# A fused second batch norm, its shift on GpSimd, and all chunk normalisations on ScalarE

### What does this kernel compute?

```python
x = x + _L0_conv_ref(_gn(x), negative_dict)
x = x + _L1_conv_ref(_gn(x), w_dw, w_pw, g1, b1, m1, v1, g2, b2, m2, v2)
# L0: every pixel is compared with 512 dictionary rows
sim = einsum('bchw,nc->bnhw', f_norm, d_norm); dist = (1.0 - sim) * 0.5
out = x * (1 - replace_map) + negative_dict[argmin(dist)] * replace_map   # replace_map: min(dist) < 0.625
# L1: signs of inputs and of weights
out = depthwise 3x3(sign(x), sign(w_dw)); out = batchnorm(out, g1, b1, m1, v1)
out = pointwise(sign(out), sign(w_pw));   out = batchnorm(out, g2, b2, m2, v2)
def batchnorm(y, g, b, m, v):
    inv = g * lax.rsqrt(v + EPS)
    return y * inv[None, :, None, None] + (b - m * inv)[None, :, None, None]
```

### What does the change do?

Four blocks of eight had their float32 chunks normalised by ScalarE and four by VectorE; now ScalarE does all eight. The second batch norm was a ScalarE instruction on the product in PSUM, followed by VectorE's addition to `X`. Now VectorE does `product * scale + X` in one instruction, and GpSimd adds the norm's shift to `X` beforehand, after the signs of that part of `X` are taken, once for each of the 16 units of a picture, in steps 8 to 21.

```diff
-NORMED_BY_ACT = (0, 1, NB - 2, NB - 1)
...
+            def add_bias(q, half, i):
+
+                u, k = i // KC, i % KC
+                r0, r1 = rows_of(u)
+                pool.wait_ge(sign_ok, q * CS + i + 1)
+                xv = X[:, half, k].rearrange("p (h r w) -> p h (r w)", h=2, w=W)[:, :, r0 * W:r1 * W]
+                pool.tensor_scalar(xv, xv, bn_b[:, 1, k:k + 1], 1.0, ALU.add,
+                                   ALU.mult).then_inc(bias_ok, 1)
...
                     if before:
                         for i in UNITS.get(s + 1, []):
                             pack(p - 1, i)
+                        for i in UNITS.get(s, []):
+                            add_bias(p - 1, 1 - half, i)
                     if match and b + 1 < NB:
                         if t == NT - 2:
                             add_squares(p, b + 1, 1)
...
+            pool.wait_ge(dve_setup, 3)
...
-            def second_norm(q, u, m):
-
-                n = m % KC
-                act.wait_ge(pw_ok, q * 2 * CS + (2 * KC * u + m + 1))
-                a.activation(pwp[m % 2][:], pwp[m % 2][:], ACT.Identity, bias=bn_b[:, 1, n:n + 1],
-                             scale=bn_i[:, 1, n:n + 1]).then_inc(y_ok, 1)
...
-                    if before:
-                        for u, m in products_of(s - 1):
-                            second_norm(q, u, m)
                     if match and b + 1 < NB:
-                        if b + 1 in NORMED_BY_ACT:
-                            norm_chunk(p, half, b + 1, t)
+                        norm_chunk(p, half, b + 1, t)
                         high(p, half, b + 1, t)
...
-            def norm_chunk(p, half, b, k):
-
-
-                at_least(dve, lo_ok, cnt(p, b, KC, max(k - 1, 0)))
-                v.tensor_scalar(g_ring[:, k % 2], X[:, half, k, px(b)], gm[:, k:k + 1],
-                                aff_g[:, 0, k:k + 1], ALU.subtract, ALU.mult).then_inc(g_ok, 1)
...
             def finish(q, half, u, m):
 
-                dve.wait_ge(y_ok, q * 2 * CS + (2 * KC * u + m + 1))
-                xv = X[:, half, m % KC, px(u + m // KC * NU)]
-                v.tensor_tensor(xv, pwp[m % 2][:], xv, ALU.add).then_inc(out_ok, 1)
+                n = m % KC
+                wait_all(dve, (pw_ok, q * 2 * CS + (2 * KC * u + m + 1)),
+                              (bias_ok, q * CS + (KC * u + n + 1)))
+                xv = X[:, half, n, px(u + m // KC * NU)]
+                v.scalar_tensor_tensor(xv, pwp[m % 2][:], bn_i[:, 1, n:n + 1], xv, ALU.mult,
+                                       ALU.add).then_inc(out_ok, 1)
...
-                    if match and b + 1 < NB and b + 1 not in NORMED_BY_ACT:
-                        norm_chunk(p, half, b + 1, t)
```

More of the change, by code:

```diff
@@ L247, in conv_net @@
         pw_ok = sem("pw_ok")
-        y_ok = sem("y_ok")
+        bias_ok = sem("bias_ok")
         out_ok = sem("out_ok")
@@ L383, in gather, with period @@
                                             ).then_inc(gathered[s], 16)
-            def period(p, before, match, more):
+            def period(p, half, before, match, more):
                 for s in range(STEPS):
@@ L414, in _ @@
                 add_squares(0, 0, k)
-            period(0, False, True, True)
+            pool.wait_ge(dve_setup, 3)
+            period(0, 0, False, True, True)
             for pair in range(NI // 2 - 1):
                 p = pair * 2 + 1
[L418 to L421, removed]
+                period(p, 1, True, True, True)
+                period(p + 1, 0, True, True, True)
+            period(NI - 1, 1, True, True, False)
+            period(NI, 0, True, False, False)
         @block.scalar
```

### Where does the old version spend its time?

How to read it: one execution, slowest core, us unless ns; L and a number is a source line. 1 busy time by engine, 2 the same in 40 slices (tenths; PEclk the granted TensorE clock), 3 DMA queues, 4 the chain that set the end, 5 groups by cost and what they waited for, 6 DMA issues and landing times.

```text
span 3185.0 us, 44338 instructions
## 1 busy us (share of the span) xinstructions
PE 2768.6 (87%) x14448; PEld 1349.1 (42%) x14448; DVE 2690.6 (84%) x5739; ACT 2449.0 (77%) x3618; POOL 1951.9 (61%) x1934
## 2 busy tenths in 40 slices
PE   3789889798998989989898898989889898897978
PEld 1344444344444444444444443444444444443433
DVE  6998879888898888888988898888888889898764
ACT  4568788687886878788687886978778687886867
POOL 3766576665666656576665766656566665766642
PEclk9999999899999999999999999999999999999989
DMA  7214425234252443515335252443515335252232
GB/s 252 66 54 142 156 86 193 73 133 159 93 192 60 172 128 104 193 47 198 100 133 163 89 193 73 158 134 104 197 43 185 119 119 172 79 194 86 82 105 106
DMA packets 180151, 408.72 MB, mean 128 GB/s; under 512 B 15041, under 2 KB 15041, under 8 KB 179906
## 3 DMA queue, kind: packets, MB, share of 16 engines
q1 hardware_dynamic: 138962, 271.64, 25.0%
q0 software_dynamic: 40960, 134.25, 14.0%
HBM read 271.62 MB, written 135.27 MB: 128 GB/s over the span
## 4 chain that ended last, share of the span: by engine, by line
POOL 23%; PE 22%; DVE 20%; issue 15%; ACT 12%; DMA 8%; SPq 0%; POOLq 0%; DVEq 0%; ACTq 0%
PE dwp L927 7%; POOL rows L381 6%; DMA out<-X 6%; POOL sq_sum L351 6%; POOL plane L372 5%; POOL g_lo L358 5%; PE pwp L943 4%; ACT halves L495 3%; DVE X L744 3%; DVE back L736 3%; DVE bn L642 3%; PE sim L885 2%; PE sim L887 2%; PE sim L886 2%; DVE tops L709 2%
## 5 line engine op out<-in xcount | busy, mean ns | idle before, releaser
L358 POOL TENSOR_TENSOR g_lo<-g_ring,g_hi 128x512 f16<-128x512 f32 x512 | 598.5, 1174 | 813.7 <-DVE g_ring L694 468.7
L885 PE MATMUL sim<-dT_hi,g_hi 128*128 128x512 f16 x2048 | 792.1, 387 | 53.2 <-POOL g_lo L358 40.5
L886 PE MATMUL sim<-dT_lo,g_hi 128*128 128x512 f16 x2048 | 791.5, 386 | 0.0
L887 PE MATMUL sim<-dT_hi,g_lo 128*128 128x512 f16 x2048 | 791.2, 386 | 0.0
L927 PE MATMUL dwp<-plane,diag 128*128 128x512 bf16 x2304 | 568.6, 396 | 88.1 <-POOL plane L372 83.4
L381 POOL DMA_INDIRECT rows<-table,row_at x512 | 490.6, 958 | 238.3 <-issue 110.6
L478 ACT ACTIVATE g_sel<-X,aff 128x512 f32<-128x512 f32 x512 | 411.3, 803 | 194.9 <-DVE back L736 194.9
L709 DVE MAX8 tops<-sim 128x8 f32<-128x512 f32 x512 | 355.0, 693 | 225.1 <-PE sim L887 225.0
L943 PE MATMUL pwp<-mid,pw 128*128 128x512 fp8e4 x2048 | 484.1, 379 | 17.7 <-DVE X L759 9.2
L515 ACT ACTIVATE pwp<-pwp,bn_b,bn_i 128x512 f32<-128x512 f32 x512 | 376.3, 744 | 93.2 <-PE pwp L943 71.6
L736 DVE COPY_PREDICATED back<-misc,g_sel 128x512 f32<-128x512 int32 x512 | 355.2, 694 | 89.8 <-PE back L912 73.4
(11 more groups left out here) (98 smaller groups left out, 3449.6 us busy)
## 6 DMA issues: line engine op xcount, KB each, us to landing
X<-in_x SPq DMA_DIRECT2D x96, 1024.0 KB, 6.4
out<-X SPq DMA_DIRECT2D x96, 1024.0 KB, 4.2
X<-in_x SPq DMA_DIRECT2D x64, 512.0 KB, 4.5
out<-X SPq DMA_DIRECT2D x64, 512.0 KB, 5.3
rows<-table,row_at POOLq DMA_INDIRECT x512, 3.8
rows<-in_L_conv_negative_dict SPq DMA_DIRECT2D x1, 1024.0 KB, 5.9
X<-in_L_conv_w_pw SPq DMA_DIRECT2D x1, 1024.0 KB, 7.8
bnv<-in_L_conv_g SPq DMA_DIRECT2D x2, 2.0 KB, 6.2
```

The costliest lines, as they stand in the source:

```text
L358: pool.tensor_tensor(g_lo[:, b % 2, k], g_ring[:, k % 2], g_hi[:, b % 2, k], ALU.subtract).then_inc(lo_ok, 1)
L885: t_.matmul(sim[t % 2][:], g_hi[:, s, k, px_t], dT_hi[:, k], start=(k == 0), stop=False)
L886: t_.matmul(sim[t % 2][:], g_hi[:, s, k, px_t], dT_lo[:, k], start=False, stop=False)
L887: last = t_.matmul(sim[t % 2][:], g_lo[:, s, k, px_t], dT_hi[:, k], start=False, stop=(k == KC - 1))
```

### How fast was the old version?

| what | value |
|---|---|
| median of three runs | 3181.5 us |
| profiled execution, its own time | 3186.8 us |
| span of the profile | 3185.0 us |
| TensorE matmul busy | 2768.6 us (87%) |
| VectorE busy | 2690.6 us (84%) |
| ScalarE busy | 2449.0 us (77%) |
| GpSimd busy | 1951.9 us (61%) |
| mean DMA rate | 128 GB/s |

### What did the forecast say?

TensorE was taken to set the pace over most of a picture, with engines waiting for each other in order around its turn; 3181.5 - 40 - 16 + 6 gave about 3130 us, range 3070 to 3192 us, 8 times in 10.

### Did it help?

New time over old: 1.0063, so slower.

Over 20 runs of each the changed kernel took 3203.9 us and the kernel before 3182.0 us: a ratio of 1.0063, with a 95% interval of 1.0047 to 1.0079. The change made the kernel slower by 0.6%.

A forecast was written before the change was run, and what follows sets the result against it.

The forecast's parts named there:

- three terms of its sum: Off 3181.5 us: 40 us for chunks off VectorE, 16 us for the last add's path; plus 6 us for GpSimd's additions.
- 56 us of gains: The gain side: 40 us from chunks taken off VectorE and 16 us from the last add straight behind its product.
- The full stretch: Most of a picture: TensorE busy 23.63 of 24 us between 1072 and 1096 us, so relieving another engine gains nothing.
- the charge of 0.4 us per picture: Where GpSimd's packing is already late, as at the full stretch's start, the additions cost 6 us in all.
- this way to slower: Additions delay GpSimd's low halves and packings; TensorE waits: 3255 us, or 3215 with a third through; slower in all 0.14.
- The size of an addition: One GpSimd addition of 1024 elements takes an estimated 1.0 us, 256 us in all, nearly all hidden in its waits.
- The held chunk normalisation: Before TensorE's full stretch, VectorE's 4.54 us chunk delays its similarity search; removal gains 2.5 us per picture, 40 us.
- The gain at the end of a picture: Last products, stores and next loads: add without a 0.74 us ScalarE step between gains 1 us per picture, 16 us.

### Why was the prediction wrong?

The forecast was 3130 us, a range of 3070 to 3192 us and a chance of 0.75 for faster. Measured were 3203.9 us, slower by 0.6%. All three terms of its sum missed. It booked 56 us of gains; without the additions (and so without the second norm's shift) the kernel was 15 us faster than before (3166.9 against 3182.0 us; 21 us by the ratio to the kernel before of the same occasion). It booked 6 us for the additions; they cost 37 us.

**The main cause of the measured outcome** is the place of the new additions in GpSimd's order. GpSimd packs the planes that TensorE's depthwise products need, and behind a block's last step a packing follows the squares and the gather of the dictionary rows. An addition in that step pushes it back by 1.1 us, past the moment at which TensorE wants it, three times in a picture. There the packing came 11.31 us after the one before it instead of 10.24 us, and TensorE stood idle for 0.46 us. Without the additions the kernel took 3166.9 us, with the same additions moved one or two steps later 3168.2 us, and with plain writes of the same length in their place 3205.9 us. So 36 us hang on where the additions stand in GpSimd's order, and not on what they compute. With only the three at the block ends moved, the kernel took 3186.6 us, and TensorE's waits for packings fell from 76 to 31 (95.0 to 76.2 us): these 17 us are the half that comes from those waits. The other half shows as VectorE's wait for the next picture's loads, 53.6 us against 26.8 us with more additions moved. Of the transfers ahead of these loads one store lands after 8.0 us instead of 6.6; how the place of the remaining additions brings that about is open.

**The full stretch.** The prediction said that TensorE is full in the middle of a picture, so that relief there is worth nothing, and that the additions disappear in GpSimd's waits. The first half held. The second failed, and with it the charge of 0.4 us per picture, 6 us in all. The measured charge was 37 us, 2.5 us for each of 15 pictures (a picture takes 193.8 us with the additions and 191.3 us without). The waits of GpSimd are real (in the kernel before, its low halves alone had 813.7 us of idle time before them), but they do not lie between the gather and the packing behind it, where the line is tight. The sum of a stretch's idle time was taken for slack at each of its points. The prediction had named this way to slower, at 3215 us if a third of the additions' time came through, with a chance of 0.14 for slower in all. That 3215 lies near 3203.9 is in part luck: it set 85 us of cost against 50 us of gain, and measured were 37 us against 15.

**The size of an addition** was estimated at 1.0 us from two short copies, and measured at 1.12 us for 1024 elements. This was near enough. The GPSIMD Engine Reference of the Trainium skill, in its section "Elementwise — side-by-side cycle accounting", has 1.03 cycles for an element in its simplest bodies (those with its k at most 2), which at 1.2 GHz gives an estimate of 0.86 ns. Here 128 elements more cost 0.10 us (1118 ns for 1024, 1221 ns for 1152), about 0.80 ns for each, so the trace is near it and a little below.

**The held chunk normalisation.** The prediction took the 4.54 us instruction on VectorE for the cause of open time at the start of the packings, and expected 2.5 us per picture from its removal, 40 us. Set against the kernel before, nothing of that came in a steady picture (one behind the first and ahead of the last): with the chunks on ScalarE and no additions it takes 191.3 us, against 191.4 us before. In the kernel before TensorE waited in that place for GpSimd's packing, which stands behind four gathers and a low half:

```profile
1214.38 4.02 PE L927 MATMUL dwp<-plane,diag 128*128 128x512 bf16 x9 [3.82 <-POOL plane L372]
```

VectorE's hold, from 1211.31 to 1215.85 us, ran beside that wait. After the change `sq_lo`, the instruction in which VectorE takes the low half of the sums of squares, was held there for up to 7.5 us instead. But the chunks are not worth nothing. With the additions in place, putting them back on VectorE made the kernel 36 us slower (3239.8 against 3203.9 us), 2.2 us in each picture and 7.9 us at the start. That is near the 40 us of the prediction, under another condition: there the additions lengthened the line in which GpSimd's low halves wait for these chunks. What the chunks are worth without the additions, no run shows by itself.

**The gain at the end of a picture.** The prediction counted 1 us per picture, 16 us, for a last add that starts right behind its product. In steady pictures it did not show: the last stores and loads follow each other without a pause. With all additions one or two steps later, VectorE's search of step 26 (of 32) comes 1.0 us earlier in the picture than before the change (means over twelve steady pictures of the two traces), yet the last load is issued 169.0 us after the picture's first search in one and 169.1 us in the other. The third store from the end was issued 0.9 us earlier (150.8 against 151.7 us) and took 6.6 us to land instead of 5.0. With stores of half the size, and so half of the output left out, the picture takes (3045.2 - 223.0) / 15 = 188.1 us instead of 191.3, and the kernel 3120.5 us. How much of the 191.4 us of the kernel before hangs on this chain no run shows. What came was at the two ends of the kernel. A small instruction of VectorE that comes once in a picture marks them: up to its first run the kernel got 7.9 us shorter, which is the chunks' gain in the first picture, and after its last run 9.5 us, which is the gain of the second norm, as the end stayed at 76.0 us with the chunks put back. The sum had no term for either end, but these 17 us are why the kernel with the additions out of the way is faster than before at all.

**The engines' totals.** Taking 202.5 us of instructions off VectorE left its busy time where it was (2690.6 and 2689.0 us). `sq_lo` took back 104 us, the four small instructions that choose a block's rows 48 us and the last add, fused with the scale, 27.5 us (738 ns instead of 680). A part of what is called busy is a hold by GpSimd, and it did not leave here with the instruction that showed it.

### What carries over to other kernels?

When work is moved to an engine with idle time, look for the instruction of that engine that another one waits for most closely, and put the new work behind it, not in front: here the same 256 additions cost 36 us in one order and nothing that could be measured in another. An instruction with an odd maximum (4.5 us where others take 0.54) is evidence of a hold, but before its removal is booked as a gain, ask what the limiting engine waits for at that moment. And before a shorter path is booked once per iteration, look whether a chain of transfers already runs without pauses behind it.

### What did the runs show of the hardware?

Some VectorE instructions wait while GpSimd works. Among them are `sq_lo`, which reads two tensors in SBUF (0.67 us at its shortest), and the float32 chunk normalisation, which reads one tensor and two columns of scalars (0.54 us or 4.54 us). The length was not expected. `sq_lo` was held through a whole run of six GpSimd instructions, for 7.51 us, and ended inside the seventh. The small instructions of the choice were let in behind each single GpSimd instruction: after the changed kernel's packing had ended at 1041.33 us, `taken` ran until the addition ended at 1042.42 us. VectorE's timeline there:

```profile
1040.38 0.96 DVE L715 SCALAR_TENSOR_TENSOR q_min<-tops 128x4 f32<-128x4 f32 x1
1041.38 1.05 DVE L717 SCALAR_TENSOR_TENSOR taken<-q_min,n 128x4 f32<-128x4 f32 x1
1042.46 1.22 DVE L720 TENSOR_SCALAR kept<-taken 128x4 bf16<-128x4 f32 x1
```

The page "SBUF — State Buffer" of the Trainium skill, in its section "Who interferes with whom", says that a VectorE instruction with two SBUF inputs contends with a GpSimd instruction that reads SBUF, and not with one that only writes it. The runs agree: with plain writes in place of the additions the longest `sq_lo` was 4.0 us instead of 7.5 us, and it ended while the first of these writes was running. The same page, in its section "SBUF: two separate sides", says that the one that starts first has the shared ports for its whole instruction while the other blocks. The hold of `sq_lo` was longer than any one instruction of GpSimd, the longest of which took 1.28 us in that run. Why the long instruction was not let in between two GpSimd instructions and the short ones were is not settled by these runs.

The landing time of a store was not the same in all kernels either. The third store from a picture's end, 512 KB, landed after 5.0 us in the kernel before and after 8.0 us with three additions moved (means over twelve steady pictures of each trace). In the first it was issued 2.0 us behind the load ahead of it and 2.0 us behind the start of a block's gathers, in the second 0.4 us and 3.2 us. Between the two lie the kernel with all additions one or two steps later (6.6 us; 0.7 and 2.5 us) and the changed kernel (7.2 us; 0.4 and 2.7 us). That these transfers slow each other is argued from this, not shown.
